# A fused state-space and feed-forward layer: C rows of the first chunk copied once and kept, weight halves of the first pass made one unit earlier

### What does this kernel compute?

```python
# x: (1, 2048, 1024) f32;  mod = silu(c) @ wmod, six vectors of 1024
h  = layernorm(x) * (1 + ca) + sa
xp = h @ x_proj_w.T                      # per token: dt_in (32), B (16), C (16)
dt = softplus(dt_in @ dt_proj_w.T + dt_proj_b)
state = exp(dt[..., None] * A) * state + dt[..., None] * B[:, :, None, :] * h[..., None]   # scan over tokens, 16 states
y  = einsum('bdn,bn->bd', state, C) + D * h
x  = x + ga * y
h  = layernorm(x) * (1 + cb) + sb
gate, up = lora_matmul(h, gate_w, ...), lora_matmul(h, up_w, ...)        # 1024 -> 2752
x  = x + gb * lora_matmul(silu(gate) * up, down_w, ...)                  # 2752 -> 1024
```

### What does the change do?

The 16 C rows of the first chunk are spread and copied in its first sixteen groups and kept: four in the C buffers, one in a spare tile, eleven in the y buffer of the third chunk. Groups 16 to 63 spread and copy no C row, and their B broadcast waits for the product that last used the bank, not for a copy. The x load of the third chunk, into that y buffer, moves from group 30 to after the last group of the first chunk. In the first pass the high half of a weight is made three units ahead (two before), the low half two ahead (one before), and its store and the following raw load stand one unit earlier.

```diff
--- before.py
+++ after.py
@@ -64,9 +64,10 @@
 SLOT = GU_COLS
 W_SLOTS, RAW_SLOTS, BANKS = 4, 2, 4
 PREP_SLOTS = W_SLOTS
-AHEAD_HI = 2
+AHEAD_HI, AHEAD_LO = 3, 2
 RING, C_SLOTS = 4, 3
-RING_FIRST, C_FIRST = 5, 5
+RING_FIRST = 5
+C_IN_ROWS = C_SLOTS * TM // CH[0]
 
 BC0, BC1, DA0, DA1 = range(4)
 
@@ -116,6 +117,14 @@
 
 def row_state(k):
     return (0, k % NS) if k < GROUPS else (1 + (k - GROUPS) // NS, (k - GROUPS) % NS)
+
+
+def c_copies(k):
+    return min(k + 1, NS) if k < GROUPS else NS + k - GROUPS + 1
+
+
+def c_is_kept(k):
+    return NS <= k < GROUPS
 
 
 def last_group_of_row(k):
@@ -237,7 +246,6 @@
             at.setdefault(5 + 4 * j + max(0, k - (k > 1)), []).append((kind, late_of(b) if kind == "late" else b))
         at.setdefault(j if j < MOD_SLOTS else 7 + 4 * (j - MOD_SLOTS), []).append(("lmod", b))
     at.setdefault(5 + 4 * (3 * a), []).append(("mod", 2))
-    at.setdefault(30, []).append(("lx", 2))
     last, done = 62, PREP_BEFORE
     for n in range(GROUPS):
         out.append(("grp", 0, n))
@@ -249,6 +257,7 @@
             out.append(("prep", done))
             done += 1
     assert done == NPREP
+    out += [("lx", 2)]
     for n in range(LEADS[0]):
         out += [("grp", 1, n)]
         if n == 1:
@@ -474,8 +483,13 @@
         def c_of(k):
             c, _ = row_state(k)
             if c == 0:
-                i = k % C_FIRST
-                return c_row[:, :, :].rearrange("p s t -> p (s t)")[:, i * CH[0]:(i + 1) * CH[0]] if i + 1 < C_FIRST else tda[:, 0:CH[0]]
+                s = k % NS
+                if s < C_IN_ROWS:
+                    return c_row[:, :, :].rearrange("p s t -> p (s t)")[:, s * CH[0]:(s + 1) * CH[0]]
+                if s == C_IN_ROWS:
+                    return tda[:, 0:CH[0]]
+                at = (s - C_IN_ROWS - 1) * CH[0]
+                return y[:, 2, :, :].rearrange("p k t -> p (k t)")[:, at:at + CH[0]]
             return c_row[:, (k - GROUPS) % C_SLOTS, 0:CH[c]]
 
         def y_summed(engine, c):
@@ -536,6 +550,8 @@
             def load_x(c):
                 if c >= 3:
                     sp.wait_ge(d_out[c % 3], 16 * ND * (c // 3))
+                elif c == 2:
+                    sp.wait_ge(g_hc, GROUPS)
                 sp.dma_start(y[:, c % 3, :, 0:CH[c]], x_t[:, :, AT[c]:AT[c] + CH[c]]).then_inc(d_x[c % 3], 16)
 
             def load_raw(k):
@@ -598,10 +614,10 @@
                     store_out(c - 1, ND - 1)
                     if c + 2 < CHUNKS:
                         load_x(c + 2)
-                if g in OTF:
-                    store_otf(g)
-                    if OTF.index(g) + RAW_SLOTS < len(OTF):
-                        load_raw(OTF.index(g) + RAW_SLOTS)
+                if g + 1 in OTF:
+                    store_otf(g + 1)
+                    if OTF.index(g + 1) + RAW_SLOTS < len(OTF):
+                        load_raw(OTF.index(g + 1) + RAW_SLOTS)
                 if g + W_SLOTS < CHUNKS * NU:
                     load_pair(g + W_SLOTS)
                 if u and UNITS[u - 1][:2] == ("down", len(PARTS) - 1):
@@ -651,6 +667,8 @@
                 return ND - 2 if (k, c) == (1, 0) else ND // 2
 
             def c_bcast(k):
+                if c_is_kept(k):
+                    return
                 c, s = row_state(k)
                 at = RANK + NS + s
                 pe.wait_ge(v_xs, c + 1)
@@ -661,7 +679,10 @@
             def b_bcast(k):
                 c, s = row_state(k)
                 at = RANK + s
-                pe.wait_ge(a_bc, k + 1)
+                if c_is_kept(k):
+                    pe.wait_ge(v_dbx, last_group_of_row(k - 2) + 1)
+                else:
+                    pe.wait_ge(a_bc, c_copies(k))
                 mm(SC[:, BC0 + k % 2, 0:CH[c]], sel[:, at:at + 1].to_broadcast([P, P]), xs[:, c % 2, 0:CH[c]], start=True, stop=True).then_inc(pe_b, 1)
 
             def add_states(n):
@@ -830,13 +851,13 @@
                     A(decays(c, n, a), tile_of(dtb, c, i), ACT.Exp, scale=aneg[:, i * NS + s:i * NS + s + 1]).then_inc(a_da[a], 1)
 
             def copy_c(k):
-                act.wait_ge(pe_c, k + 1)
+                if c_is_kept(k):
+                    return
+                act.wait_ge(pe_c, c_copies(k))
                 if k >= GROUPS + C_SLOTS:
                     act.wait_ge(g_hc, last_group_of_row(k - C_SLOTS) + 1)
                 elif k >= GROUPS:
-                    act.wait_ge(g_hc, k - 2)
-                elif k >= C_FIRST:
-                    act.wait_ge(g_hc, k - C_FIRST + 1)
+                    act.wait_ge(g_hc, GROUPS - NS + C_IN_ROWS)
                 A(c_of(k), SC[:, BC0 + k % 2, 0:CH[row_state(k)[0]]], ACT.Copy).then_inc(a_bc, 1)
 
             def keep_state(c, n):
@@ -922,7 +943,8 @@
                     c = p[1]
                     act.wait_ge(pe_xp, c + 1)
                     if c >= 2:
-                        act.wait_ge(pe_c, rows_before(c - 1))
+                        act.wait_ge(pe_c, c_copies(rows_before(c - 1) - 1))
+                        act.wait_ge(pe_b, rows_before(c - 1))
                         act.wait_ge(pe_dt, ND * (c - 1))
                     A(xs[:, c % 2, 0:CH[c]], bank_of("proj", c), ACT.Copy).then_inc(a_xs, 1)
                 elif kind == "sp":
@@ -1271,7 +1293,7 @@
                     buf = ring_of(c, n)
                     if group_id(c, n) > GROUPS:
                         add(*divmod(group_id(c, n) - 1, GROUPS))
-                    pool.wait_ge(a_bc, k + 1)
+                    pool.wait_ge(a_bc, c_copies(k))
                     pool.wait_ge(a_save, group_id(c, n) + 1)
                     G.tensor_tensor(buf, buf, over_pair(c_of(k)), ALU.mult).then_inc(g_hc, 1)
                     if not group_after(c, n):
@@ -1292,11 +1314,14 @@
 
             for p in FIRST:
                 piece(p)
+            for g in range(AHEAD_LO):
+                if g in OTF:
+                    lo_in_pass(g)
             for c in range(CHUNKS):
                 for u in range(NU):
                     g = c * NU + u
-                    if g + 1 in OTF:
-                        lo_in_pass(g + 1)
+                    if g + AHEAD_LO in OTF:
+                        lo_in_pass(g + AHEAD_LO)
                     for p in PIECES[c][u]:
                         piece(p)
                     if g:
```

### Where does the old version spend its time?

One profiled execution on the slowest core, in us unless ns is written; L12 is line 12 of the kernel. 1 busy time (PEld: TensorE's weight loads), 2 busy tenths in 40 slices (PEclk: granted clock), 3 DMA queues, 4 the chain that ended last, 5 costly groups with the idle time before them and its releaser, 6 DMA issues.

```text
span 2325.6 us, 33254 instructions
## 1 busy us (share of the span) xinstructions
PE 2064.8 (89%) x11700; PEld 1875.5 (81%) x11700; DVE 1444.6 (62%) x2119; ACT 1061.0 (46%) x2378; POOL 1543.6 (66%) x960
## 2 busy tenths in 40 slices
PE   7577765878788999999999989999989999999999
PEld 4233324767777988888999989999889999999999
DVE  4664667667756778867778767778757774211111
ACT  3776766565535555544555444545444332310000
POOL 1477768997887797868877867867859896110100
PEclk9797867889888999999999999999999999999999
DMA  9799774777868677767577666677677877787786
GB/s 359 287 348 350 258 285 157 265 251 271 298 215 306 227 254 249 282 216 272 200 264 249 223 227 255 221 252 258 219 226 261 276 248 272 245 298 264 254 291 221
DMA packets 121205, 603.01 MB, mean 259 GB/s; under 512 B 10576, under 2 KB 23120, under 8 KB 80464
## 3 DMA queue, kind: packets, MB, share of 16 engines
q1 hardware_dynamic: 121040, 600.89, 73.4%
HBM read 514.63 MB, written 86.21 MB: 258 GB/s over the span
## 4 chain that ended last, share of the span: by engine, by line
PE 59%; DVE 14%; ACT 8%; issue 8%; POOL 6%; DMA 3%; DVEq 0%; ACTq 0%; SPq 0%; POOLq 0%
PE FP L759 50%; DVE ring L1162 6%; PE FP L647 4%; DVE ring L1047 3%; POOL ring L1276 2%; DVE FP L1137 2%; ACT SC L830 1%; ACT sqb L947 1%; PE FP L783 1%; DMA raw<-w_gu 1%; PE FP L720 1%; PE FP L676 1%; POOL y L1251 1%; DMA wts<-w_scratch 1%; POOL xlo L1267 1%
## 5 line engine op out<-in xcount | busy, mean ns | idle before, releaser
L759 PE MATMUL FP<-xhi,wts 128*128 128x368 f32 (+2 forms) x4320 | 1079.3, 326 | 76.8 <-issue 28.0
L759 PEld LDWEIGHTS FP<-xhi,wts 128*128 128x128 f32 x4320 | 774.8, 194 | 86.8 <-issue 78.3
L1276 POOL TENSOR_TENSOR ring<-ring,c_row 128x736 f32<-128x736 f32 (+2 forms) x372 | 621.2, 1670 | 295.6 <-ACT hst L847 295.1
L830 ACT ACTIVATE SC<-dtb,aneg 128x368 f32<-128x368 f32 (+2 forms) x768 | 412.1, 545 | 730.7 <-DVE ring L1162 729.5
L759 PE MATMUL FP<-xlo,wts 128*128 128x368 f32 (+2 forms) x2160 | 700.4, 324 | 0.0
L759 PE MATMUL FP<-hhi,wts 128*128 128x368 f32 (+5 forms) x2376 | 574.3, 323 | 39.8 <-POOL hlo L1291 22.9
L1162 DVE TENSOR_TENSOR_SCAN ring<-SC,hst,ring 128x368 f32<-128x368 f32 (+1 forms) x640 | 579.7, 947 | 3.1 <-ACT SC L830 3.1
L1251 POOL TENSOR_TENSOR y<-y,ring 128x736 f32<-128x736 f32 (+1 forms) x320 | 554.7, 1733 | 13.7
L759 PEld LDWEIGHTS FP<-hhi,wts 128*128 128x128 f32 (+1 forms) x2376 | 410.5, 187 | 47.0 <-POOL hlo L1291 23.6
L759 PEld LDWEIGHTS FP<-xlo,wts 128*128 128x128 f32 x2160 | 419.3, 194 | 1.1
L1047 DVE TENSOR_TENSOR ring<-hb,SC 128x736 f32<-128x736 f32 (+2 forms) x384 | 328.2, 855 | 102.2 <-PE FP L676 76.6
(11 more groups left out here) (102 smaller groups left out, 1966.9 us busy)
## 6 DMA issues: line engine op xcount, KB each, us to landing
wts<-w_scratch SPq DMA_DIRECT2D x249, 1152.0 KB, 5.3
wts<-w_scratch SPq DMA_DIRECT2D x91, 896.0 KB, 5.0
wts<-w_scratch SPq DMA_DIRECT2D x51, 1024.0 KB, 5.4
w_scratch<-wts SPq DMA_DIRECT2D x44, 1152.0 KB, 7.4
raw<-w_gu SPq DMA_DIRECT2D x44, 576.0 KB, 6.3
modw<-mod_w SPq DMA_DIRECT2D x24, 1024.0 KB, 11.0
w_scratch<-wts SPq DMA_DIRECT2D x16, 896.0 KB, 6.4
w_scratch<-wts SPq DMA_DIRECT2D x9, 1024.0 KB, 5.2
```

Of the source, the lines that this page charges most:

```text
L759: last = mm(out, w, x, start=(start and k == 0 and e == 0), stop=(stop and k == n - 1 and e == 2))
L830: A(decays(c, n, a), tile_of(dtb, c, i), ACT.Exp, scale=aneg[:, i * NS + s:i * NS + s + 1]).then_inc(a_da[a], 1)
L1276: G.tensor_tensor(buf, buf, over_pair(c_of(k)), ALU.mult).then_inc(g_hc, 1)
```

### What were the times without the change?

| what | value |
|---|---|
| median of 3 runs | 2325.9 us (2323.68 to 2330.59) |
| the profiled execution's own time | 2327.44 us |
| its span | 2325.6 us |
| mean granted TensorE clock | 0.939 |
| busy TensorE | 2064.8 us (89%) |
| busy VectorE | 1444.6 us (62%) |
| busy ScalarE | 1061.0 us (46%) |
| busy GpSimd | 1543.6 us (66%) |
| groups of the first chunk, from the adds of L676 | 89 to 352 us |
| TensorE, first unit of the first pass | 382.91 us |
| last low half made in the first pass (L1283) starts | 716.4 us |
| one C row copied, 256 columns (L840), median | 365 ns |
| one C row spread (L659) / B row (L665) in the first chunk, median | 682 / 406 ns |
| low half of a weight made in the first pass (L1283), median | 2618 ns |
| TensorE's weight loads idle by "issue" at L759, 383 to 620 us | 50.9 us, 13 times |
| DMA share in 355 to 383 us | 0.04 |

### What was expected?

It took the C-copy loop, then nearly full DMA queues, to bound the first stage, GpSimd the first pass and TensorE later passes: 2325.9 - 20 (first stage) - 18 (first pass) = 2288 us, range 2262 to 2310.

### What happened to the run time?

Run time went down by 1.8%.

The changed kernel takes 2284.99 us in the median (2282.81 to 2287.54, four runs) beside 2324.79 us for the kernel before on the same chip. The ratio is 0.9824, with a 95% interval of 0.9808 to 0.9840: 39.8 us faster. The forecast was 2288 us.

What follows compares the result with a forecast made beforehand.

Steps and rivals of the forecast that it cites:

- First stage, forecast 20 us: 89 to 355 us, 64 groups in 266 us: dropping 48 C broadcasts and copies and freeing the B broadcast saves 20 us.
- the loop: First stage: scans, ScalarE's C copy, B broadcast, add of states, VectorE's next product; waits of 71.9 and 76.6 us could nearly vanish.
- 3 us before 222 us: First stage, 89 to 222 us: DMA share already 0.95, so only 3 us gained.
- 17 us after it: First stage, 222 to 355 us: DMA share rising from 0.80 to about 0.93 saves 19 us, of which 17 counted.
- The x load: Load moved behind the first chunk's last group: goes to a stretch with idle queues, no gain or cost counted.
- First pass, forecast 18 us (22 by the sum): 383 to about 720 us: earlier weight halves raise GpSimd's share from about 0.87 to 0.93, giving 22 us, 18 counted.
- The way to a slower kernel: First pass: early high half waits, stalling ScalarE and GpSimd, 24 us; queues take first-stage gain: 2335 us; slower 0.02.
- Later passes, forecast unchanged: Passes after the first: bound by TensorE, so they should take the same time as before.

### Why the predicted time was right, and which of its steps missed

**The main cause.** The 39.8 us come from two separate stages in nearly equal parts. With only the C rows kept and the x load moved the kernel took 2307.59 us, 21 less than the kernel before it; with only the weight halves (and their stores and raw loads) earlier 2305.56 us, 23 less. The first ends the first stage 19 us sooner because TensorE's B broadcast no longer stands behind ScalarE's C copy and, in a part whose size is less sure, because 48 copies and 48 spreads are gone. The second shortens the first pass from 345.9 to 321.3 us because TensorE no longer stops for a low half that stands behind other work in GpSimd's queue, and runs at a lower clock less often behind such stops.

**First stage, forecast 20 us, measured 19.3 us: size right, cause half told.** The forecast named a loop: scans, ScalarE's copy, B broadcast, add of states, next product. The loop was there. When the wait alone was put back, without any copy, the stage grew by 9.8 us and VectorE waited 63.7 us for the add, beside 39.9 us in the changed kernel and 76.6 us before. But the forecast gave the gain to the loop and counted the removed work only as engine time. With the copies and spreads put back and no wait for the copy, the stage of the trace grew by 6.4 us. There ScalarE's wait for scans was 13.5 us (24.4 in the changed kernel) and VectorE's wait for the add 49.6 us (39.9): an instruction without a waiter of its own takes up slack and can push back those behind it on its engine. The spreads also stopped TensorE for VectorE's products, 58.2 us beside 41.1, so the 6.4 us are not work alone. By the medians of four runs the wait cost 6.5 us and the work 3.7 us, the latter within noise. How the 19.3 us divide is thus shown only roughly: the wait is a cause, the work probably one, and up to half of the gain may be neither.

A page's rule stands behind this: the Trainium skill, "PSUM — Partial Sum Buffer", section "Engine vs sequencer instructions", says that the queues of ScalarE, VectorE and GpSimd are strictly first in, first out, and that matmuls keep program order. The trace of the kernel before agrees for GpSimd: the high half of a weight was finished at 395.85 us, but GpSimd first did the product that stood ahead of the low half, from 396.36 us, and began the low half at 397.85 us.

```profile
395.54 0.31 ACT L853 ACTIVATE wts<-raw 64x128 fp32r<-64x128 f32 x1
...
396.36 1.55 POOL L1276 TENSOR_TENSOR ring<-ring,c_row 128x640 f32<-128x640 f32 x1
```

**Which half of the stage, forecast 3 us before 222 us and 17 us after it: sizes near, the sum behind the 17 us wrong.** At 222 us the adds of 31 groups had been done before the change and of 32 after it, one group of about 4 us; three more traces with the same first stage, whose adds began 3 us earlier, have 32, 32 and 34. The queues' share was 0.95 there and is 0.96, with 366 GB/s, so the first half had little to give.

The second half was sized by the same bytes moved at a DMA share of 0.93 instead of 0.80. The share rose to 0.83 only, and the bytes were not the same. Before, 284 GB/s over 133 us are 37.8 MB; after, 288 GB/s over 112 us are 32.3 MB. Some 5.5 MB moved behind the groups, where 27 GB/s over 32 us (0.9 MB) became 190 GB/s over 34 us (6.5 MB). The x load of 1472 KB now waits for the last group, and two raw loads and three weight loads stand behind it in the queue; they were issued from 341.0 to 347.5 us before, ahead of the last add at 351.6 us. With 32.3 MB the forecast's own sum would have given a gain of 35 us (32.3 MB at 0.93 of the queues, 330 GB/s, take 98 us). The share and the bytes were both put too high, the two errors cancelled, and that the 17 us came out near was luck. The stage was paced elsewhere too, in ScalarE's wait for a raw weight (7.4 us before, 23.1 us after) and in the waits between VectorE and TensorE that remain (39.9 and 41.1 us).

```profile
355.00:387.00 32.00, 12.54 (x45) 10.10 (x46) 23.11 (x34) 23.41 (x49) 26.13 (x19) 0.63 0.07 27
```

```profile
334.00:368.00 34.00, 12.83 (x48) 10.41 (x49) 24.80 (x36) 24.18 (x50) 28.09 (x20) 0.65 0.49 190
```

**The x load.** Moving it to the end of the stage was priced at nothing. It did use idle queues: the DMA share of the 32 to 34 us between the last groups and the first pass went from 0.07 to 0.49 with no delay of the first unit behind them. From the last add to ScalarE's first copy in the first pass both kernels take 36.0 us. What the absence of these loads from the busy stretch gave was not tried alone. It is an open rival for what the wait and the work leave: 2 us by the traces, up to 9 us by the medians.

**First pass, forecast 18 us (22 by the sum), measured 24.6 us: mechanism right, undersized.** The forecast took the pass to be 339 us with GpSimd busy 0.87 of it and let the share rise to 0.93; measured are 346 us, 0.86 and 0.93. No row gave the share of 0.93 (the nearest was 0.92 over the first 177 us of the pass), so that it came out so is in part luck. The 22 us of that sum stood nearer than the 18 us it was cut to. TensorE's idle time before weight loads with no releaser shown fell from 60.3 to 26.8 us over the pass, and 11.4 us came back as waits for weight loads from the scratch tensor, which the kernel before did not have there. The waits of the first pass, of the kernel before and then of the kernel after:

```profile
PEld FP L759 <- issue: 60.3, 18, 6.0
PE FP L759 <- issue: 44.9, 12, 5.8
```

```profile
PEld FP L780 <- issue: 26.8, 12, 5.8
...
PEld FP L780 <- DMA wts<-w_scratch: 11.4, 8, 2.5
...
PE FP L780 <- issue: 6.6, 5, 2.4
```

The forecast priced a stop at its length alone. In the kernel before, the 24 matmuls behind the stop of 3.88 us took 4.35 us and the 24 ahead of it 2.84:

```profile
393.74 2.84 PE FP L759 x24
396.70 3.88 issue
400.58 4.35 PE FP L759 x24
```

TensorE's granted clock was 1.00 (2.4 GHz) in the 3 us ahead of the stop and 0.68 in the 4.5 us behind it, between that level and 1.2 GHz. In the changed kernel the stop is 0.77 us, the clock stays at 1.00 and the next 24 matmuls take 2.8 us. Over the pass the granted clock rose from 0.88 to 0.91 and TensorE's busy time fell from 274.4 to 265.0 us. A few matmul records are missing (1869 and 1851 recorded); by the mean length of one, an estimate from these rows, 7 to 9 of the 24.6 us are this clock and the rest are the stops themselves.

That it is the low half was shown by leaving it one unit ahead while the high half stayed three ahead: the first pass took 342.3 us, as without the change to the halves, and the kernel 2306.21 us. The low half was not moved with the high half left where it was, so a part for the earlier high half beside the low one is not excluded. With both halves early but the stores and raw loads at their old place the pass took 318.8 us, so those do not matter.

**The way to a slower kernel did not happen.** It was that the high half, three units ahead, must wait for the unit just finished and stall ScalarE's decays. That wait is in the trace once in the first pass:

```profile
ACT SC L851 <- DVE ring L1184: 116.6, 98, 5.9
...
ACT wts L872 <- PE FP L804: 1.6, 1, 1.6
```

In the kernel before, the first of these rows reads:

```profile
ACT SC L830 <- DVE ring L1162: 138.8, 101, 7.6
```

The price was put at 24 us and was 1.6 us, while ScalarE's wait for the scans fell from 138.8 to 116.6 us. (With the first stage's gain gone, the first pass's 18 us kept and 24 us added the kernel would take 2332 us; the 3 us more in the forecast's 2335 us had no term.) In the other cases the unit was done before ScalarE came to the high half.

**Later passes, forecast unchanged: so within what one trace can tell.** From the start of the second pass to the end the traces show 1592.1 us before and 1596.2 us after. The six kernels of the experiments have 1592.4 to 1603.6 us there. The shortest, 1592.4 us, is the one with only the halves moved. The 4.1 us are not shown to belong to the change.

The sum of 2288 us came out 3 us above the measured 2285 us. The first pass was 7 us better than counted, the first stage 1 us and the later passes 4 us worse, and the kernel before was itself 1 us faster in the runs beside the changed one (2324.79 us) than in those that the forecast started from (2325.9 us).

### What carries over to other kernels?

Where a PSUM bank is handed from one row to the next through a copy on another engine, every instruction in that engine's queue ahead of the copy is part of the loop; keeping the copied rows in a buffer that is not yet needed took away the wait (10 us here by one trace, 6.5 by medians) and the work (6 us by one trace, within noise by medians). Before an operand is prepared further ahead, find which engine's queue it lands behind: the low half one unit earlier on GpSimd, with its high half earlier too, gave 24 us of a 346 us pass, and the high half alone or the stores earlier gave none. A nearly full engine leaves room still: GpSimd was busy 0.86 of the pass before and 0.93 after, with the same work. When a gain is sized by queues that fill up, count first which bytes stay in the stretch: here 5.5 of 37.8 MB left it with a load that was priced at nothing.

### What did the runs show of the hardware?

A stop of TensorE cost more than its length. Behind a stop of 3.88 us its granted clock was 0.68 over 4.5 us, after 1.00 ahead of it, and 24 matmuls took 4.35 us instead of 2.84; behind a stop of 0.77 us the clock stayed at 1.00.

Instructions on which nothing waits may not be free in a tight stage. With 48 copies (0.400 us each on ScalarE) and 48 spreads (median 0.682 us recorded on TensorE) added, the stage was 6.4 us longer in the trace, with ScalarE busy in 88.3 of 118 us and TensorE in 78.0 of 118 us there. The spreads had a wait of their own for VectorE, and by the medians the 3.7 us are within noise, so a price for the engine time alone is not shown. The stretch with the work added, then the changed kernel:

```profile
222.00:340.00 118.00, 77.98 (x237) 37.75 (x234) 82.05 (x152) 88.31 (x214) 87.14 (x52) 0.84 0.80 274
```

```profile
222.00:340.00 118.00, 79.46 (x212) 34.68 (x211) 86.66 (x160) 83.75 (x196) 91.81 (x56) 0.78 0.84 291
```

The granted clock of TensorE in this stretch was 0.84 with the spreads in place and 0.78 in the changed kernel; both lie between the levels 1.2 and 2.4 GHz. From 90 to 330 us it was 0.84 and 0.83. The stage was the longer one at a clock no lower, so the clock does not explain the difference.

The queues ran at 366 GB/s with a share of 0.96 for 132 us. The Trainium skill, "DMA: Bandwidth & Descriptors", section "Specifications", gives about 358 GB/s as the HBM limit of one core, which is half of a stack's 716 GB/s shared by two. The stretch measured, loads and stores mixed with the kernel on one core, is 2% above that figure, and the measurement decides.
